# Gathering the meeting rows of a bidirectional dynamic-programming table on TensorE instead of VectorE

**Profile.** One profiled execution on the slowest core, in us unless ns is written; L12 is line 12 of the kernel. 1 busy time (PEld: TensorE's weight loads), 2 busy tenths in 40 slices (PEclk: granted clock), 3 DMA queues, 4 the chain that ended last, 5 costly groups with the idle time before them and its releaser, 6 DMA issues.

```text
span 179.4 us, 3483 instructions
## 1 busy us (share of the span) xinstructions
PE 110.1 (61%) x1109; PEld 76.4 (43%) x1109; DVE 152.6 (85%) x737; ACT 105.2 (59%) x195; POOL 40.4 (23%) x101
## 2 busy tenths in 40 slices
PE   6999970000167600000005979999999999999991
PEld 6799960000135300000001525665666666656671
DVE  4999968999999999999999279998899989895351
ACT  3777675799993000145050089877777786877710
POOL 7955895000000000000000000013041322222250
PEclk9999997555555895555555799999999999999999
DMA  5996008300059800020212421005463728192757
GB/s 150 354 351 208 4 11 353 135 0 0 2 200 339 285 0 0 0 74 1 73 68 79 64 33 26 0 0 62 58 64 53 81 44 96 25 114 15 105 61 177
DMA packets 19602, 16.88 MB, mean 94 GB/s; under 512 B 5760, under 2 KB 19200, under 8 KB 19456
## 3 DMA queue, kind: packets, MB, share of 16 engines
q1 hardware_dynamic: 14336, 12.69, 22.1%
q0 software_dynamic: 3808, 3.67, 17.5%
q10 hardware_dynamic: 1440, 0.30, 0.8%
HBM read 7.48 MB, written 9.18 MB: 93 GB/s over the span
## 4 chain that ended last, share of the span: by engine, by line
DVE 49%; PE 34%; POOL 6%; ACT 3%; issue 3%; DMA 2%; DVEq 0%; POOLq 0%; ACTq 0%
PE y L1346 13%; PE h L1327 8%; DVE Y L1105 6%; DVE R L873 6%; DVE stats L819 4%; PE t L1327 4%; DVE A L841 3%; DVE enter L1089 3%; PE h L1364 3%; DVE carry L861 3%; DVE bcarry L1088 3%; DVE M L862 3%; PE e L1286 3%; POOL lengths L461 3%; DMA S<-in_ctx_dram 2%
## 5 line engine op out<-in xcount | busy, mean ns | idle before, releaser
L482 POOL DMA_DIRECT2D out_dram<-E x14 | 17.0, 1217 | 127.8 <-DVE E L1073 127.8
L1346 PE MATMUL y<-w2T,XT 128*128 128x256 bf16 x256 | 37.7, 273 | 0.4 <-DVE XT L1063 0.4
L1346 PEld LDWEIGHTS y<-w2T,XT 128*128 128x128 bf16 x256 | 24.9, 98 | 14.7 <-DVE XT L1063 0.7
L1364 PE MATMUL h<-w1T 128*128 128x512 bf16 x21 | 7.2, 501 | 34.8 <-DVE XT L982 34.8
L653 ACT ACTIVATE h_int<-h,b_s 128x512 int16<-128x512 f32 x37 | 25.3, 686 | 4.9 <-PE h L1327 4.3
L1327 PE MATMUL h<-M,w1T 128*128 128x512 bf16 x74 | 21.9, 380 | 0.5 <-ACT M L646 0.4
L659 ACT ACTIVATE code<-Y,shifts 128x640 bf16<-128x640 bf16 x3 | 2.5, 830 | 29.6 <-DVE enter L1089 29.6
L1270 PE MATMUL t<-ident_bf,w_raw 128*128 128x128 bf16 x32 | 4.6, 312 | 24.5 <-ACT w_raw L587 22.9
L1063 DVE TENSOR_SCALAR XT<-h_int 128x1024 bf16<-128x1024 int16 x28 | 12.1, 440 | 8.6 <-ACT h_int L653 8.6
L1364 PEld LDWEIGHTS h<-w1T 128*128 128x128 bf16 x21 | 2.4, 123 | 39.3 <-DVE XT L982 35.7
L653 ACT ACTIVATE h_int<-t,b_s 128x512 int16<-128x512 f32 x19 | 13.0, 686 | 3.2 <-PE t L1327 3.0
(11 more groups left out here) (231 smaller groups left out, 290.2 us busy)
## 6 DMA issues: line engine op xcount, KB each, us to landing
X<-in_x_dram SPq DMA_DIRECT2D x8, 512.0 KB, 8.9
out_dram<-b_s SPq DMA_DIRECT2D x7, 512.0 KB, 5.6
out_dram<-E POOLq DMA_DIRECT2D x14, 256.0 KB, 4.5
w_raw<-in_L_ffn_w_dram SPq DMA_DIRECT2D x2, 1024.0 KB, 5.9
S<-in_ctx_dram SPq DMA_DIRECT2D x1, 512.0 KB, 4.0
out_dram<-E SPq DMA_DIRECT2D x4, 128.0 KB, 2.8
path_dram<-A SPq DMA_DIRECT2D x3, 160.0 KB, 1.8
path_dram<-XT SPq DMA_DIRECT2D x3, 160.0 KB, 1.9
```

Source lines behind the costliest of these rows:

```text
L482: nc.gpsimd.dma_start(tiles_out[:, b:b + 2, quad_of(g), :], res[:, g % 2, 2 * h:2 * h + 2, :], accum_op=ALU.add).then_inc(out_stored[g % 2 ...
L1346: mm = nc.tensor.matmul(bank67[t // 2][:, t % 2, :], hq[:, g % 2, n, t * P:t * P + P], w2T[:, n, :], start=(n == 0 and not bias), stop=(n ...
L1364: nc.tensor.matmul(bank01[1][:, :], w1T[:, 0, 0:P], w1T[:, 0, 0:512], start=True, stop=True)
```

**Old kernel.**

| what | value |
|---|---|
| median of three executions | 181.6 us |
| the profiled execution | 181.27 us, its span 179.4 us |
| granted TensorE clock, mean | 0.818 |
| VectorE busy | 152.6 us, 85% of the span |
| TensorE busy | 110.1 us, 61% |
| ScalarE busy | 105.2 us, 59% |
| chain that ended last | VectorE 49%, TensorE 34%, GpSimd 6% |

**Task.**

```python
# x: (8, 512, 256), ctx_1024: (8, 64, 256), FFN 256 -> 1024 -> 256
def _align_one(small, large):              # small = ctx (64 rows), large = layernorm(x) (512 rows)
    D = _pairwise_euclidean(small, large)
    R = _dtw_cost(D)                       # R[i,j] = D[i,j] + min(R[i-1,j], R[i,j-1], R[i-1,j-1])
    i_idx, j_idx, valid = _backtrack(R, T_small, T_large)   # argmin of (diagonal, up, left), from the last cell
    contrib = small[i_idx] * valid[:, None]
    return jnp.zeros((T_large, d)).at[j_idx].add(contrib)

x = x + vmap(_align_one)(ctx_1024, _layernorm(x))
x = x + quantised_ffn(_layernorm(x))       # two linears, 8-bit fixed point, relu between
```

**Patch.** The first seven meeting rows are no longer gathered on VectorE. ScalarE makes seven diagonal matrices `lane_of_row`, the identity scaled per partition by the marker of a row; TensorE multiplies each by its row of R and sums the seven in a PSUM bank (`met_rows`), in f32. These matmuls stand ahead of `place_tokens` in TensorE's order. VectorE adds the eighth row in the instruction that it already had for it, now with the PSUM bank as an input. The filler of forward slots 32 to 38 is a `diagonal` flag again, so the flags that were computed in five slots of the backward pass and in the chain of the meeting cell move there. Of `NL_more`, the flags plus one, ScalarE makes six of nine slots and VectorE the other three. The two transposes of the meeting costs follow each other without a flag between them, and no flag stands behind the last reduction.

```diff
--- before.py
+++ after.py
@@ -43,6 +43,7 @@
 OT = D // P
 ACT_ONE, W_ONE = 16.0, 64.0
 WARM = (14, 5, 2)
+EARLY_MORE = SLOTS - 3
 
 QMAX, QMIN = 127.0, -128.0
 
@@ -131,6 +132,7 @@
         flags_rev = XT[:, :, :, :, :].rearrange("p a u k d -> p (a u k d)").bitcast(bf16)[:, 0:SLOTS * W].rearrange(
             "p (s w) -> p s w", w=W)
         meet = sb("meet", [P, W + 1])
+        lane_of_row = sb("lane_of_row", [P, CH - 1, P])
         meet_min = sb("meet_min", [P, W])
         meet_over = sb("meet_over", [P, W])
         meet_cost = sb("meet_cost", [P, W])
@@ -205,6 +207,7 @@
         def early_sum(g, j, h):
             return (bank23, bank67)[j][h][:, 0, :] if g == 0 else early_bank[h][:, D * j:D * j + D]
 
+        met_rows = bank01[1][:, 0:W + 1]
         turn_banks = [bank01[0], bank01[1], flat4.bitcast(f32), bank5]
 
 
@@ -250,6 +253,9 @@
         back_done = sem("back_done")
         cells_done = sem("cells_done")
         own_marked = sem("own_marked")
+        lanes_marked = sem("lanes_marked")
+        rows_met = sem("rows_met")
+        more_made = sem("more_made")
         x1_ready = sem("x1_ready")
         sums_read = sem("sums_read")
         sums_copied = [sem(f"sums_copied{g}") for g in range(2)]
@@ -309,6 +315,14 @@
             at = I * h + HR * e
             dst = PB[at:at + HR, 2 * k:2 * k + 2, :, :].rearrange("i g t w -> i (g t) w")[:, h:8:2, W * cc:W * cc + W]
             queue.dma_start(dst, src).then_inc(path_in[k], 16)
+
+        def scan_count(row):
+
+            return 5 * row - 6
+
+        def flags_count(s):
+
+            return scan_count(s + 3) + 1
 
         def back_count(lo):
             return 3 + 4 * (SLOTS - lo)
@@ -565,6 +579,9 @@
             for k in range(CH + 1):
                 nc.scalar.activation(order_own[:, k, :], order_back[:, :], ACT.Copy,
                                      scale=own_slot[:, k:k + 1]).then_inc(own_marked, 1)
+            for c in range(CH - 1):
+                nc.scalar.activation(lane_of_row[:, c, :], ident[:, :], ACT.Copy,
+                                     scale=last_row[:, c:c + 1]).then_inc(lanes_marked, 1)
 
 
             act.wait_ge(w_loaded, 64)
@@ -652,6 +669,10 @@
                     act.wait_ge(hq_ready, clips_of(g - 2))
                 nc.scalar.activation(h_int[:, g % 2, n, :], hidden_banks[i % 3][:, :], ACT.Identity, bias=b1_s[:, n:n + 1],
                                      scale=1.0 / W_ONE).then_inc(h_rounded, 1)
+
+            act.wait_ge(step_done, flags_count(EARLY_MORE - 1))
+            nc.scalar.activation(NL_more[:, 0:EARLY_MORE - HR + 1, :], NL[:, HR - 1:EARLY_MORE, :], ACT.Identity,
+                                 bias=shifts[:, 6:7]).then_inc(more_made, 1)
 
             for p in range(INNER):
                 lo, hi = PIECE_AT[p], PIECE_AT[p - 1] if p else SLOTS
@@ -847,11 +868,9 @@
                 steps[0] += 1
                 ins.then_inc(step_done, 1)
 
-            def meeting_row(c):
-                if c == 0:
-                    return nc.vector.tensor_scalar(meet[:, :], R[:, HR, :], last_row[:, 0:1], None, ALU.mult)
-                return nc.vector.scalar_tensor_tensor(out=meet[:, :], in0=R[:, HR + c, :], scalar=last_row[:, c:c + 1],
-                                                      in1=meet[:, :], op0=ALU.mult, op1=ALU.add)
+            def last_meeting_row():
+                return nc.vector.scalar_tensor_tensor(out=meet[:, :], in0=R[:, SLOTS - 1, :], scalar=last_row[:, CH - 1:CH],
+                                                      in1=met_rows, op0=ALU.mult, op1=ALU.add)
 
             def forward(lo, hi):
                 for s in range(lo, hi):
@@ -861,9 +880,7 @@
                         signal(nc.vector.stream_shuffle(carry[:, s:s + 1], R[:, s, W:W + 1], right))
                     signal(nc.vector.tensor_tensor(M[:, s, 1:W + 1], R[:, s, 1:W + 1], R[:, s, 0:W], ALU.min))
                     ready = steps[0]
-                    if s >= HR:
-                        signal(meeting_row(s - HR))
-                    elif s >= 2:
+                    if s >= 2:
                         signal(diagonal(s - 2))
                     v.wait_ge(step_done, ready)
                     if s == 0:
@@ -921,7 +938,8 @@
                 v.wait_ge(dve_order, own[0] - behind)
 
             v.wait_ge(step_done, scan_at[SLOTS - 2])
-            chained(meeting_row(CH - 1))
+            v.wait_ge(rows_met, 1)
+            chained(last_meeting_row())
             signal(nc.vector.tensor_tensor(M[:, SLOTS - 1, 1:W + 1], R[:, SLOTS - 1, 1:W + 1], R[:, SLOTS - 1, 0:W], ALU.min))
             chain_wait()
             chained(nc.vector.tensor_tensor(meet_min[:, :], meet[:, 1:W + 1], meet[:, 0:W], ALU.min))
@@ -932,11 +950,11 @@
             flags_at = steps[0]
             chain_wait()
             chained(nc.vector.tensor_tensor(meet_cost[:, :], meet[:, 1:W + 1], meet_over[:, W - 1::-1], ALU.add))
-            signal(diagonal(HR - 2))
+            signal(diagonal(SLOTS - 3))
             chain_wait()
             chained(nc.vector.tensor_reduce(best[:, :], meet_cost[:, :], mybir.AxisListType.X, ALU.min))
             v.wait_ge(step_done, flags_at)
-            signal(nc.vector.tensor_scalar(NL_more[:, :, :], NL[:, HR - 1:SLOTS, :], 1.0, None, ALU.add))
+            signal(nc.vector.tensor_scalar(NL_more[:, EARLY_MORE - HR + 1:, :], NL[:, EARLY_MORE:SLOTS, :], 1.0, None, ALU.add))
             chain_wait()
             chained(nc.vector.scalar_tensor_tensor(out=meet_at[:, :], in0=meet_cost[:, :], scalar=best[:, :], in1=order[:, 0, :],
                                                    op0=ALU.is_equal, op1=ALU.mult))
@@ -945,34 +963,28 @@
             chained(nc.vector.reduce_max(best_at[:, :], meet_at[:, :], mybir.AxisListType.X))
             chain_wait(1)
             chained(nc.vector.transpose(bests_T[:, 0, :], bests[:, 0, :]))
-            signal(diagonal(SLOTS - 1))
-            diagonals_at = {SLOTS - 1: steps[0]}
             chain_wait(1)
             chained(nc.vector.transpose(bests_T[:, 1, :], best_at[:, :].to_broadcast([P, TW])))
             chain_wait(1)
             chained(nc.vector.tensor_reduce(least[:, :], bests_T[:, 0, :], mybir.AxisListType.X, ALU.min))
-            signal(diagonal(HR - 1))
+            signal(diagonal(SLOTS - 1))
             chain_wait()
             chained(nc.vector.scalar_tensor_tensor(out=chosen[:, :], in0=bests_T[:, 0, :], scalar=least[:, :],
                                                    in1=bests_T[:, 1, :], op0=ALU.is_equal, op1=ALU.mult))
-            signal(diagonal(HR + 6))
-            diagonals_at[HR + 6] = steps[0]
+            signal(diagonal(SLOTS - 2))
             chain_wait()
             chained(nc.vector.reduce_max(start[:, :], chosen[:, :], mybir.AxisListType.X))
-            signal(diagonal(HR + 5))
-            diagonals_at[HR + 5] = steps[0]
+            v.wait_ge(more_made, 1)
             chain_wait()
 
             def start_at(lo, hi):
                 return nc.vector.scalar_tensor_tensor(out=NL_start[:, lo:hi, :], in0=order_own[:, lo:hi, :], scalar=start[:, :],
                                                       in1=NL_more[:, lo:hi, :], op0=ALU.not_equal, op1=ALU.mult)
 
-            v.wait_ge(step_done, diagonals_at[SLOTS - 1])
+            v.wait_ge(step_done, steps[0])
 
 
             def steps_of(s):
-                if s in diagonals_at and s < SLOTS - 1:
-                    v.wait_ge(step_done, diagonals_at[s])
                 return nc.vector.scalar_tensor_tensor(out=code[:, s, :], in0=A[:, s, :], scalar=1.0,
                                                       in1=NL[:, s, 1:W + 1], op0=ALU.add, op1=ALU.mult)
 
@@ -1093,9 +1105,6 @@
                     if s + 1 in PIECE_AT[INNER:]:
                         p = PIECE_AT.index(s + 1)
                         on_path(s + 1, PIECE_AT[p - 1])
-                    if HR <= s - 2:
-                        signal(diagonal(s - 2))
-                        diagonals_at[s - 2] = steps[0]
 
                 v.wait_ge(back_done, n)
                 if s >= HR - 1:
@@ -1354,6 +1363,11 @@
             pe.wait_ge(prods_made, 3 * (LOADS - 1) + 8)
             pe.wait_ge(std_ready, LOADS)
             pe.wait_ge(sum_copied, LOADS)
+            pe.wait_ge(lanes_marked, CH - 1)
+            for c in range(CH - 1):
+                pe.wait_ge(step_done, scan_count(HR + c))
+                mm = nc.tensor.matmul(met_rows, lane_of_row[:, c, :], R[:, HR + c, :], start=(c == 0), stop=(c == CH - 2))
+            mm.then_inc(rows_met, 1)
             for g in range(2):
                 place_tokens(g)
             pe.wait_ge(cells_done, 2)
```

**Outcome.** Run time went down by 0.5%.

The changed kernel takes 181.04 us (median of 20 executions, 180.56 to 181.61) against 181.98 us of the kernel before in the same runs: ratio 0.995, 95% interval 0.9939 to 0.9962, so 0.7 to 1.1 us less. The profiled execution took 180.76 us (before 181.27), with a span of 179.0 us (before 179.4).

A forecast was written before the change was run, and what follows sets the result against it. VectorE was taken as the bound, without idle time from 37 to 96 us. The terms 0.4 + 0.05 + 0.1 + 0.1 - 0.05 = 0.6 us saved gave 181.0 us expected, between 180.5 and 181.5.

The forecast's parts named there:

- Forward pass, 0.4 us: Seven forward slots on VectorE: a 285 ns meeting row gives way to a 219 ns diagonal flag, about 0.06 us each.
- Five diagonals out of the backward pass, 0.05 us: Backward pass on VectorE: removing five flags saves almost nothing, as each fits the gap between `enter` and the scan.
- Chain of the meeting cell, 0.2 us: Meeting cell on VectorE: about 0.1 us from a shorter `NL_more` and another 0.1 us from two flags fewer.
- the 0.1 us for the two flags fewer: Chain of the meeting cell: two flags fewer make another 0.1 us visible.
- the 0.1 for the shorter instruction: Chain of the meeting cell: `NL_more` shrinks to a third of its 0.31 us instruction, saving about 0.1 us.
- TensorE is in time, closely, with 0.5 us for the last matmul: Before the eighth gather: the matmul, estimated at 0.5 us at half clock with two handovers, fits in about 0.75 us.
- 0.05 us for reading PSUM: Eighth gather on VectorE: reading its input from PSUM perhaps gives 0.05 us of the gain back.
- The clock in `keep_warm` as the way to a slower kernel: Seventh matmul 0.3 us late, clock in `keep_warm` rises later, costing 0.5 us: 181.8 us; chance of slower 0.07.

**Why the prediction was right, and which terms were off.**

The main cause of the gain that the traces show, 0.42 of 0.48 us, is that the gathers left the slots of the forward pass. In these slots on VectorE the scan starts 0.25 us after the minimum on which it depends, and an independent filler 0.13 us after the minimum. So between the minimum of a slot and its scan there is room for one filler of 0.13 us. The diagonal flag fits and costs 0.01 us; the gather holds the engine 0.20 us and stuck out by 0.06. Seven slots went from 0.76 to 0.79 us down to 0.72 to 0.73, and the forward pass from 30.10 to 29.68 us. With the gathers alone moved and every flag left where it was, it takes 29.60 us, and VectorE ends its backward pass 0.38 us earlier than before; with the gathers put back as a second filler each slot takes 0.92 us and the kernel is 0.92 us slower than the one before (ratio 1.0053, 1.0032 to 1.0074).

That the time came out at 181.04 us with 181.0 forecast is partly luck. The forecast took 0.6 us off 181.6; in the comparison the kernel before took 181.98 and the difference was 0.94, and the two deviations nearly cancel.

Point by point:

- *Forward pass, 0.4 us.* Right: 0.42.
- *Five diagonals out of the backward pass, 0.05 us, because they sit in the gap ahead of the scan.* Right: first to last backward scan 28.90 before, 28.86 after. The Trainium skill, "VectorE: DVE Perf Modes", in "Rules for kernel authors" advises to minimise the number of instructions in a chain; "The DRAIN you can't avoid" says, at its beginning, that an instruction that is not held starts earlier. The rows agree with the latter: independent instructions start 0.13 us apart although one lasts 0.22. The former speaks of instructions that follow from one another; the five flags stood beside the chain, and five fewer of them were worth 0.04 us, not five times 0.13.
- *Chain of the meeting cell, 0.2 us.* Too large: 0.11. Moving six of nine slots of the flags plus one to ScalarE gave 0.10 us between `best` and `meet_at`, but the wait for ScalarE took 0.07 back between `start` and `NL_start`. With the flags plus one whole on VectorE and no such wait the chain takes 3.41 us against 3.39. The other 0.09 us of the 0.11 come from what that kernel has in common with the change: the second transpose starts 0.13 us after the first (before 0.23), no flag stands behind the last reduction (0.02), and `chosen` starts 0.03 later behind `least`. So the 0.1 us for the two flags fewer was right, and the 0.1 for the shorter instruction was mostly lost again. The prediction had no term for a wait that is already fulfilled.
- *TensorE is in time, closely, with 0.5 us for the last matmul; 0.05 us for reading PSUM.* This failed, by little. The last f32 gather took 0.75 us from its row to its end, two matmuls with a weight load each in the records, at a granted clock of 0.5, and VectorE waited 0.09 us. With the tokens placed first the clock was 1.0, the same took 0.50 us, and the wait was gone. Reading PSUM costs nothing visible: the instruction takes 0.28 us, from SBUF it took 0.29.
- *The clock in `keep_warm` as the way to a slower kernel.* It did not turn the result, but where the rise falls does matter: in two profiles of the changed kernel it came 3.5 and 5.0 us after the last backward scan, and the stage behind, which starts with the `stats`, began 5.39 and 5.86 us after that scan. The late rise is not tied to the change by any run.

The sum of the terms as measured is -0.42 - 0.04 - 0.11 + 0.09 = -0.48 us, against 0.6 forecast. Timed, the gain was 0.94 us (0.7 to 1.1) in the comparison of 20 executions each, and 0.79 (0.4 to 1.2) when both kernels were timed again (180.56 against 181.35 us). The second interval covers 0.48, the first does not. The remaining 0.2 to 0.6 us of the first are not in any VectorE stretch of the forward and backward passes, which repeat within 0.05 us over two profiles of each kernel, and not in the profiled tails either: from the last backward scan to the end both kernels took 82.65 us in the first pair of profiles and 82.73 in the second. Nor do they lie ahead of the first forward scan, which starts at 33.87 and 33.80 us before and at 33.95 and 33.84 after. No profiled execution shows them, and what makes them is open.

Other kernels show the same gap in both directions. With the gathers alone moved, the timing gave 0.09 us where the trace has 0.38. With the flags plus one whole on VectorE it gave 0.33, where the trace has 0.43. With the gathers put back as a second filler the kernel lost 0.92, where the trace has 0.76. So the timed medians confirm the direction of the change and the cost of the second filler, but not shares of a few tenths of a microsecond; those stand on the rows.

**What to carry to other kernels.**

In a serial chain on one engine, price an independent instruction by what it exceeds of the gap in which it sits, not by its duration: one short filler cost 0.01 us, a filler 0.07 us longer cost 0.06 in every slot, and a second filler cost all of its 0.20. Before splitting a small instruction between engines, add the wait for the other engine, also when it is fulfilled long before: here it took 0.07 us of the 0.10 gained. When TensorE is to return a short result to a waiting engine, look at the granted clock of that moment and put other matmuls that are due anyway ahead of it, not behind. And when a change is worth half a microsecond in 181, read its terms from the same stretches of two profiles, and do not expect the timed medians to resolve them.

**What the runs showed of the hardware.**

- A wait on ScalarE fulfilled 2 us earlier cost VectorE 0.07 us between two instructions of which the second depends on the first and nothing stands between them (0.28 to 0.29 against 0.21 us from `start` to `NL_start`). A wait on TensorE fulfilled 0.26 us earlier, behind a running scan, cost nothing (0.38 us from the scan to the gather with and without it).
- A 128x128 by 128x65 f32 product is two matmuls and two weight loads in the records; from complete row to last result it took 0.75 us at a granted clock of 0.5 and 0.50 at 1.0: half the clock costs 0.25 us, not a factor of two.
- With one gather per slot on TensorE the granted clock stayed at 0.5 from 59 to 64 us, with TensorE shown busy 0.97 of the last of them. In the changed kernel it rose at 69.1, with the tokens' matmuls running since 63.79 (in its second profile at 67.1, running since 63.70); with the tokens first, which started at 55.90, at 58.8.
